# Reordering one cycle of a software pipeline: transposes, mask multiply, exponentials and copies

**Profile.** How to read it: one execution, slowest core, us unless ns; L and a number is a source line. 1 busy time by engine, 2 the same in 40 slices (tenths; PEclk the granted TensorE clock), 3 DMA queues, 4 the chain that set the end, 5 groups by cost and what they waited for, 6 DMA issues and landing times.

```text
span 1225.3 us, 25943 instructions
## 1 busy us (share of the span) xinstructions
PE 1085.0 (89%) x8144; PEld 817.0 (67%) x8144; DVE 889.5 (73%) x1956; ACT 867.2 (71%) x2965; POOL 694.0 (57%) x784
## 2 busy tenths in 40 slices
PE   3598989989899898989989899898998989899998
PEld 2376766767676676766767666676766767677776
DVE  5678687786868768777786877867677687776653
ACT  2387768677777777668677686767777776786875
POOL 1265466555556555556554655655565555565664
PEclk9699999999999999999999999999999999999999
DMA  4000000000000000000000000000000000000000
GB/s 170 0 2 1 6 1 0 4 0 4 0 0 4 0 4 0 4 0 0 4 0 4 0 0 4 0 4 0 4 0 0 4 0 4 0 1 6 1 6 5
DMA packets 9470, 7.68 MB, mean 6 GB/s; under 512 B 1880, under 2 KB 8160, under 8 KB 9440
## 3 DMA queue, kind: packets, MB, share of 16 engines
q1 hardware_dynamic: 9008, 7.04, 1.7%
q10 hardware_dynamic: 432, 0.26, 0.1%
HBM read 5.20 MB, written 2.10 MB: 6 GB/s over the span
## 4 chain that ended last, share of the span: by engine, by line
PE 54%; DVE 28%; issue 15%; POOL 1%; DVEq 1%; ACT 1%; DMA 0%; POOLq 0%; ACTq 0%
PE ps_t L835 20%; PE ps_s L823 12%; DVE negmax L611 9%; DVE o_m L628 5%; PE ps_v L812 5%; PE ps_m L862 5%; PE ps_v L847 4%; DVE rdn L494 2%; DVE run_n L480 2%; PE ps_m L806 1%; DVE eq L567 1%; DVE st L447 1%; PE ps_m L807 1%; PE ps_v L753 1%; PE ps_v L782 1%
## 5 line engine op out<-in xcount | busy, mean ns | idle before, releaser
L233 POOL TENSOR_TENSOR prob<-prob,fac 128x512 f32<-128x512 f32 x512 | 528.0, 1063 | 263.4 <-DVE fac L622 263.4
L362 ACT ACTIVATE prob<-ps_s,negmax 128x256 f32<-128x256 f32 x1024 | 474.0, 482 | 174.9 <-DVE negmax L611 174.9
L368 ACT ACTIVATE probT<-ps_t 128x512 f32<-128x512 f32 x512 | 282.0, 614 | 90.9 <-PE ps_t L835 88.9
L611 DVE TENSOR_REDUCE negmax<-ps_s 128x4 f32<-128x1024 f32 x256 | 301.4, 1218 | 50.0 <-PE ps_s L823 49.9
L835 PE MATMUL ps_t<-ident,prob 128*128 128x128 f32 x2048 | 282.5, 280 | 58.9 <-DVE o_m L628 57.8
L835 PEld LDWEIGHTS ps_t<-ident,prob 128*128 128x128 f32 x2048 | 221.9, 142 | 100.4 <-issue 74.1
L823 PE MATMUL ps_s<-k_m,q_m 64*128 64x256 f32 x2048 | 257.5, 391 | 0.3
L847 PE MATMUL ps_v<-probT,v_m 128*64 128x256 f32 x2048 | 249.5, 385 | 0.1
L362 ACT ACTIVATION_READ_ACCUMULATOR prob<-ps_s,negmax 128x1 f32 x1024 | 219.8, 215 | 0.0
L823 PEld LDWEIGHTS ps_s<-k_m,q_m 64*128 64x128 f32 x2048 | 188.8, 187 | 42.2 <-ACT prob L362 16.8
L847 PEld LDWEIGHTS ps_v<-probT,v_m 128*64 128x64 f32 x2048 | 135.6, 136 | 97.9 <-issue 42.1
(11 more groups left out here) (105 smaller groups left out, 895.4 us busy)
## 6 DMA issues: line engine op xcount, KB each, us to landing
out<-xs SPq DMA_DIRECT2D x16, 128.0 KB, 1.8
xs<-in_x SPq DMA_DIRECT2D x1, 768.0 KB, 10.5
q_w<-in_qW SPq DMA_DIRECT2D x1, 512.0 KB, 5.9
k_w<-in_kW SPq DMA_DIRECT2D x1, 512.0 KB, 6.8
v_w<-in_vW SPq DMA_DIRECT2D x1, 512.0 KB, 7.6
v_b<-in_vb SPq DMA_DIRECT2D x1, 512.0 KB, 8.4
o_w<-in_oW SPq DMA_DIRECT2D x1, 512.0 KB, 9.2
w_gates<-in_W ACTq DMA_DIRECT2D x1, 256.0 KB, 3.2
```

What stands on the lines that cost most here:

```text
L233: pool.tensor_tensor(pr, pr, bc(fac[:, u * 4 + 2 * h:u * 4 + 2 * h + 2], T), ALU.mult).then_inc(s["scaled_ready"], 1)
L362: act.activation(prob[u][:, c * T:(c + 1) * T], ps_s[r][:, c * T:(c + 1) * T], ACT.Exp, bias=negmax[:, u * 4 + c:u * 4 + c + 1], accum_out ...
L368: act.activation(probT[r][:, h * 512:(h + 1) * 512], ps_t[h][:, :], ACT.Copy).then_inc(s["pT_ready"], 1)
L611: dve.tensor_reduce(negmax[:, u * 4:u * 4 + 4], ps_s[r][:, :].rearrange("p (c k) -> p c k", c=4), AX.X, ALU.max, negate=True).then_inc(s[" ...
```

**Timings so far.**

| | us |
|---|---|
| median of 3 runs | 1226.25 (1225.36 to 1226.77) |
| the profiled execution, its own time | 1227.08 |
| its span in the trace | 1225.3 |
| PE busy | 1085.0 (89%) |
| DVE busy | 889.5 (73%) |
| ACT busy | 867.2 (71%) |
| POOL busy | 694.0 (57%) |

**Computes.**

```python
def expert_step(acc, params):
    q = (x @ qw.T + qb_).reshape(B, S, H, Dh).transpose(0, 2, 1, 3)   # k, v alike
    scores = jnp.einsum('bhqd,bhkd->bhqk', q, k) * scale
    p = jax.nn.softmax(scores, axis=-1)
    o = jnp.einsum('bhqk,bhkd->bhqd', p, v)
    o = o.transpose(0, 2, 1, 3).reshape(B, S, E) @ ow.T + ob_
    return (acc + o * g[..., None], None)
out, _ = jax.lax.scan(expert_step, jnp.zeros_like(x), (qW, qb, kW, kb, vW, vb, oW, ob, gates))
```

**Change tried.** On TensorE the transposes of rank 0 (`to_keys(..., 0)`) go ahead of the wait for `om_ready`, and those of rank 1 ahead of `v_proj`. On VectorE `masked` stands right behind the two maxima, and the side work is spread over other places. On ScalarE the first two copies to `probT` stand between and behind the last exponentials. The transposes of the choices move from `ps_v` to `ps_m`, to the end of cycle p = 6, and the mask matmuls to p = 7.

```diff
@@ ScalarE, cycle
                 exp(n, p, 1, 0)
                 exp(n, p, 1, 1)
+                exp(n, p, 1, 2)
+                if exists(n - 1):
+                    to_sbuf(n - 1, 0, 0)
+                exp(n, p, 1, 3)
+                if exists(n - 1):
+                    to_sbuf(n - 1, 0, 1)
...
-                if q2 is not None and p == 6:
-                    choices_t(q2)
-                if exists(n - 1):
-                    to_sbuf(n - 1, 0, 0)
-                    to_sbuf(n - 1, 0, 1)
                 if exists(n + 1):
                     k_evac(n + 1, (p + 1) % PAIRS)
-                exp(n, p, 1, 2)
-                exp(n, p, 1, 3)
...
+                if q2 is not None and p == 6:
+                    choices_t(q2)
@@ VectorE
-            def denominator_chunks(q, first):
-                if first == 0:
+            def denominator_chunk(q, k):
+                if k == 0:
                     dve.wait_ge(s["dn_ready"], q + 1)
-                for k in range(first, first + 2):
-                    dve.reciprocal(rdn[:, k * 64:(k + 1) * 64], dn[:, k * 64:(k + 1) * 64]).then_inc(s["rdn_ready"], 1)
+                dve.reciprocal(rdn[:, k * 64:(k + 1) * 64], dn[:, k * 64:(k + 1) * 64]).then_inc(s["rdn_ready"], 1)
@@ VectorE, cycle
-                if q2 is not None and p == 7:
-                    masks(q2)
                 maxes(n, p, 0)
                 maxes(n, p, 1)
+                if exists(n - 2):
+                    masked(n - 2, b if p >= 2 else b - 1)
...
+                if q1 is not None and p == 2:
+                    forget_chunks(q1, 0)
                 if q1 is not None and p == 3:
-                    forget_chunks(q1, 2)
+                    scans(q1)
                 if q1 is not None and p == 4:
-                    scans(q1)
+                    denominators(q1)
+                    denominator_chunk(q1, 0)
...
-                if q1 is not None and p == 7:
-                    denominator_chunks(q1, 2)
-                if exists(n - 2):
-                    masked(n - 2, b if p >= 2 else b - 1)
+                if q2 is not None and p == 7:
+                    masks(q2)
...
+                if q1 is not None and p == 5:
+                    denominator_chunk(q1, 2)
...
                 if q1 is not None and p == 2:
-                    forget_chunks(q1, 0)
+                    forget_chunks(q1, 2)
...
                 if q1 is not None and p == 4:
-                    denominators(q1)
+                    denominator_chunk(q1, 1)
...
                 if q1 is not None and p == 6:
-                    denominator_chunks(q1, 0)
+                    denominator_chunk(q1, 3)
                     scan_c(q1)
@@ TensorE, cycle
                 scores(n, p)
                 if exists(n - 2):
                     values(n - 2, (p - 2) % PAIRS, n + 1)
+                if q2 is not None and p == 7:
+                    masks(q2)
+                    to_keys(n - 1, (p - 1) % PAIRS, 0)
                 if exists(n + 1):
                     ps_m_free(b, p, q2, q1)
...
                     qk_proj((p + 1) % PAIRS)
+                if exists(n - 1) and not (q2 is not None and p == 7):
+                    to_keys(n - 1, (p - 1) % PAIRS, 0)
+
                 if exists(n - 2):
                     pe.wait_ge(s["om_ready"], n - 1)
...
-                if q2 is not None and p == 6:
-                    choices_t(q2)
                 if exists(n - 1):
-                    to_keys(n - 1, (p - 1) % PAIRS, 0)
+                    to_keys(n - 1, (p - 1) % PAIRS, 1)
                 if exists(n + 1):
...
-                    if q2 is not None and p == 6:
-                        pe.wait_ge(s["gT_ready"], q2 + 1)
                     v_proj((p + 1) % PAIRS)
-                if exists(n - 1):
-                    to_keys(n - 1, (p - 1) % PAIRS, 1)
...
                 if q2 is not None and p == 6:
-                    masks(q2)
+                    choices_t(q2)
```

More of the change, by code:

```diff
@@ L341, in choices_t @@
                 act.wait_ge(s["goh_ps"], q + 1)
-                act.activation(ohT[:, :], ps_v[:, 0:T], ACT.Copy)
+                act.activation(ohT[:, :], ps_m[:, 0:T], ACT.Copy)
                 if not (isinstance(q, int) and q == 0):
                     act.wait_ge(s["gcur_ready"], q)
-                act.activation(g_T[:, :], ps_v[:, 0:T], ACT.Copy).then_inc(s["gT_ready"], 1)
+                act.activation(g_T[:, :], ps_m[:, 0:T], ACT.Copy).then_inc(s["gT_ready"], 1)
             def tokens_in(q):
@@ L702, in _ @@
             denominators(0)
-            denominator_chunks(0, 0)
-            denominator_chunks(0, 2)
+            for k in range(4):
+                denominator_chunk(0, k)
             scan_c(0)
@@ L722, in _ @@
             gates(0)
-            denominator_chunks(1, 0)
-            denominator_chunks(1, 2)
+            for k in range(4):
+                denominator_chunk(1, k)
             masks(0)
@@ L794, in choices_t @@
                 pe.wait_ge(s["goh_ready"], q + 1)
-                transpose2(ps_v, goh, "goh_ps")
+                transpose2(ps_m, goh, "goh_ps")
             def masks(q):
@@ L955, in _ @@
             logits(0)
+            pe.wait_ge(s["lg_ready"], 1)
             choices_t(0)
             pe.wait_ge(s["expand_ready"], 2)
-            pe.wait_ge(s["lg_ready"], 1)
             masks(0)
```

**Forecast.** TensorE, busy for 89% of the span, was taken as the bound, its loop idling mostly for o_m. Winning 48 us and losing about 25 us to the copies left about 25 us net: 1200 us, range 1162 to 1231.

**Effect.** Change in run time: +2.5%.

The changed kernel takes 1259.11 us (median of 4 runs, 1257.84 to 1261.49), against 1226.51 us (4 runs) for the kernel before: a ratio of 1.0253, 95% interval 1.0223 to 1.0283. It is 2.5% slower. The profiled execution took 1261.49 us, its span is 1259.6 us.

The account below looks back on a forecast made before the run.

Parts of the forecast that it names:

- the wait for the mask multiply would vanish: TensorE's transposes: eight transposes (1.09 us) fill the gap and the multiply moves forward, so the 57.8 us wait goes.
- the copies would become a new wait: TensorE's last eight transposes wait for ScalarE's bank copies; second copy ends at 7.4 us, cycle about 8.5 us.
- the sum over cycles: Whole loop: 48 us won in cycles that waited for o_m, about 25 us lost in the others, net about 25.
- The count of waits: TensorE's loop: an estimated 87 of 128 cycles waited for o_m, each to gain about 0.55 us.
- the 25 foretold: Cycles already near TensorE's own work may lose 0.4 to 0.8 us to the copies, about 25 us in all.
- late VectorE work holds up the next maxima: VectorE side work after the values' later bias add delays maxima; in the slower case 0.3 us in 48 cycles, 14 us.
- a shorter pitch of the exponentials: ScalarE: exponentials following each other at a shorter pitch were to offset the delayed maxima; no size given.
- the 0.48 us of its sum: ScalarE: time per exponential, taken seven times and once more in the sum that ends the second copy at 7.4 us.

**Why the prediction was wrong.**

The prediction was 1200 us, faster; the kernel takes 1259.11 us, 2.5% slower. The main cause is the order on ScalarE. The two copies that free TensorE's transpose banks now stand behind seven exponentials and behind the eighth, and this closes a ring, a path of waits that leads from one instruction back to the same instruction a cycle later: scores, first maximum, seven exponentials, copy, exponential, copy, transposes, values projection, next scores. It takes 8.33 us in a cycle with no side work at all (a plain cycle), where the kernel before needed 7.20. With two exponentials moved back behind the two copies and the copy of the keys, and all else of the change kept, the kernel took 1193.26 us, 66 us less and 2.9% below the kernel before.

In what follows p is the place of a cycle in its sequence (0 to 7), and the lengths of cycles are means of sequences 1 to 13.

- That the wait for the mask multiply would vanish held: TensorE's transposes waited 57.8 us for it before and 0.8 us after. The new order on VectorE alone, on the kernel before, was worth 0.95% (1217.45 us).
- That the copies would become a new wait, and set a cycle of about 8.5 us, held too: 8.33 us measured. The mechanism was named and its length nearly right.
- The step that failed is the sum over cycles: each cycle that had waited for the multiply was to gain 0.55 us, some 87 of them 48 us, and the others were to lose about 25 us. The count of waits was about right: in sequences 1 to 13 six of eight cycles waited. But the gain was read from one cycle, p = 5, whose wait is among the longest (1.57 us in the mean), since some 2 us of VectorE's side work stand ahead of the multiply there. Of the six, p = 4, 5 and 6 gained 0.36, 0.66 and 0.24 us, 16 us over 13 sequences; at 0.55 us each, the six would have won 43. The other three, p = 0, 1 and 7, lost 0.04, 0.59 and 0.54 us, 15 us in all. The two that hadn't waited, p = 2 and 3, lost 0.87 and 0.39 us, 16 us in all. The first and the two last sequences lost another 18 us. So losses of 50 us, twice the 25 foretold, stand against a gain of 16 instead of 48, and the 34 us between them are the difference of the two spans (1225.3 and 1259.6 us).
- Even the gain in p = 4 isn't the usual case. It comes from four sequences in which the kernel before waited 2.1 us there, and in two of these TensorE's granted clock fell to 0.50 as well. In the other nine the cycle went from 8.95 to 9.10 us and lost.
- Counting waits hid this. A cycle with a wait for the multiply could still be short: p = 0, 1 and 7 waited 0.87, 0.92 and 0.65 us, and in p = 7 the kernel before needed 8.38 us in all, hardly more than the ring of 8.33. And matmuls of side work at a cycle's end come on top of the ring rather than into a wait: in p = 2 the projection of the output takes 4.0 us, and the cycle went from 11.48 us, all TensorE, to 12.35, which is the ring plus those 4.0 us. The prediction took the 8.5 us as the length of the cycles that had waited, where the ring is a floor under every cycle, and side matmuls come on top.
- That late VectorE work holds up the next maxima was named as a risk, and is real (in p = 1 the maximum starts about 0.6 us late behind the residual add), but it isn't the main cause: the kernel at 1193.26 us keeps VectorE's new order, and the plain cycle, which has no such work, lost 1.13 us.
- That a shorter pitch of the exponentials would offset this isn't seen. In the cycle p = 5 that the prediction read they start every 0.45 us, before and after the change. Against the 0.48 us of its sum that is 0.2 us for seven, the difference between its 8.5 and the ring's 8.33.

Moving the values projection back in between the two groups of transposes, without touching ScalarE, recovered 33 us (1225.93 us) and brought the plain cycle to 7.87 us: the projection's 0.45 us had been the tail of the ring. With both put back, ScalarE's order and the projection, the plain cycle is 7.20 us again and the kernel takes 1187.05 us. In the plain cycle the two steps add (0.68 and 0.46 us alone, 1.13 together). Over the kernel they do not: 66 and 33 us alone, 72 together. The trace with both put back shows where: the projection in its old place waits for the router's copies (11.9 us each for two of them, 16.4 us for the bias add), and p = 2 and 3 are 0.69 and 0.88 us longer than with ScalarE's order put back alone.

The Trainium skill, page "Perfetto Trace Analysis", section "Optimization Strategy", advises to find the gaps on the engine that matters and the semaphore behind each, and to let that dependency start sooner or finish faster. The trace agrees as far as the gap goes, 57.8 us to 0.8; here the gap came back behind another semaphore, 117.3 us for the copies.

**What to carry to other kernels.**

Before filling an engine's wait in a loop, add up the ring that the new order closes: from one instruction through all engines back to the same instruction a cycle later. Its length is a floor for every cycle, also for those that had no wait; compare it with the shortest cycle in the trace, not with a typical one. An engine that is busy for 70% of the time, as ScalarE is here (69%), can set this floor by its order alone: put what frees another engine's buffers ahead of work that nobody waits for yet.

**What the runs showed of the hardware.**

With VectorE's new order alone, TensorE's clock fell inside the loop, in a kernel in which TensorE is busy for 90% of the span. In cycle p = 6 the transposes of the choices waited 2.15 us for VectorE's gates. Then the granted clock went from 1.00 (2.4 GHz) to 0.50 (1.2 GHz). The windows of that kernel (us; length, PE busy and count; granted clock; DMA share; GB/s) and three groups of transposes from its timeline:

```profile
684.50:688.50 4.00, 4.00 (x33) 1.00 0.00 0
688.50:692.00 3.50, 1.35 (x8) 1.00 0.00 0
...
693.50:696.00 2.50, 2.50 (x14) 0.50 0.00 0
```

```profile
691.56 0.41 PE L755 MATMUL ps_v<-ident,goh 128*128 128x128 f32 x2 [2.15 <-DVE goh L586]
691.80 1.05 PE L837 MATMUL ps_t<-ident,prob 128*128 128x128 f32 x8
...
693.56 1.91 PE L837 MATMUL ps_t<-ident,prob 128*128 128x128 f32 x8
```

Eight such transposes take 1.91 instead of 1.05 us. The wait is 2.12 to 2.16 us in each of sequences 1 to 13. In six of them the clock stayed and this cycle takes 10.1 us; in seven it fell and the cycle takes 11.3 to 11.5 us. The seven falls come to about 10 us (an estimate, 7 x 1.4) of that kernel's 1217.45.

The kernel before shows the same in cycle p = 4. Four of its sequences have a wait of 2.12 to 2.13 us for the mask multiply there; in two of them the clock fell to 0.50 (11.4 us), in the other two it stayed (9.85 us). In the nine others the wait is 1.2 us, and the cycle takes 8.95 us. One of the falls:

```profile
530.46 0.33 PE L787 MATMUL ps_v<-ident,hr_b 128*128 128x128 f32 x1 [2.13 <-DVE o_m L628]
```

```profile
531.00:532.00 1.00, 1.00 (x6) 0.50 0.00 0
```

Why the same wait lets the clock fall in one sequence and not in the next is left open. The change, which moves the transposes of the choices to the cycle's end, has cycle p = 6 at 9.28 to 9.29 us in sequences 1 to 13.
